# The third phase's front worked sequence by sequence up to keys and queries, the second group's front moved behind the first units, and later loads held back

### What does this kernel compute?

```python
x = x + _L0_ffn_ref(...)      # phase 2 leaves two expert rows for each token; phase 3 gathers and adds them
x = x + _L1_attn_ref(_layernorm(x), mask, Wq, Wk, Wv, gq, bq, gk, bk, Wo, bo)
x = x + _L1_xattn_ref(_layernorm(x), ctx_1024, ctx_1024, W_proj, b_proj)
x = x + _L1_ffn_ref(_layernorm(x), weight, bias, delta_w, delta_act)

def _L1_attn_ref(x, ...):                 # H = 16 heads of 8 features
    q, k, v = heads(x @ Wq.T), heads(x @ Wk.T), heads(x @ Wv.T)
    q, k = _layernorm(q, gq, bq), _layernorm(k, gk, bk)   # over the 8 features of a head
    scores = where(causal, q @ k.T, -1e30)
    return merge(softmax(scores) @ v) @ Wo.T + bo
```

### What was edited?

- Group 0 (FRONT, PARTS, PART_AT): each sequence has its own statistics, power, scaling, transpose, projection and copies. The norm of keys and queries is done in three parts: sequence 0, sequence 1, sequences 2 and 3. Unit 0 follows part 0; parts 1 and 2 and their transposes stand in slots -3 to 5.
- A transpose fill now holds the 16 heads of one sequence (quads of one sequence), for all groups, and not four heads of four sequences; waits for free buffers become per sequence.
- Group 1: gathers in slots -9 to -5 and not -33 to -26; sums, norm, transpose, projection (two sequences per fill, through bank 7), values and square in slots -1 to 5 and not -24 to -14; norm of keys and queries in slots 5 to 6; transposes in slots 7 to 13.
- Loads of x for group 2 and everything behind them on the sync queue wait until group 1's gathers have landed.
- Gathers and first sums of group 2 stand one slot later.

```diff
 SELF_BY_SLOT = {
-    1: {"load": -43, **{f"gather{k}": k - 33 for k in range(2 * GS)},
-        "sum0": -24, "sum1": -23, "sum2": -22, "sum3": -21, "stat0": -21, "stat1": -21, "nm": -19, "xn0": -19, "xn1": -19,
-        "dxt": -18, "bias": -18, "qk0": -17, "qk1": -16, "qk2": -15, "qk3": -14, "square": -14, "v": -17, "reduce": -1,
-        "guess": 0, "inv0": 0, "inv1": 1, "inv2": 1, "kn": 2, "qn": 2,
-        "kt0": 2, "qt0": 3, "kt1": 4, "qt1": 5, "kt2": 6, "qt2": 7, "kt3": 7, "qt3": 8},
+    0: {**{name: None for name in ("stat0", "stat1", "nm", "xn0", "xn1", "dxt", "qk0", "qk1", "qk2", "qk3", "square", "v",
+                                   "reduce", "guess", "inv0", "inv1", "inv2", "kn", "qn", "qt0")},
+        "load": -44, **{f"gather{k}": at for k, at in enumerate((-16, -16, -15, -15, -11, -11, -10, -10))},
+        "sum0": -12, "sum1": -11, "sum2": -10, "sum3": -6, "bias": -3,
+        "kt0": -5, "kt1": 0, "qt1": 1, "kt2": 2, "qt2": 2, "kt3": 4, "qt3": 5},
+    1: {"load": -43, **{f"gather{k}": at for k, at in enumerate((-9, -9, -8, -8, -7, -7, -5, -5))},
+        "sum0": -1, "sum1": 0, "sum2": 0, "sum3": 1, "stat0": 1, "stat1": 1, "nm": 2, "xn0": 2, "xn1": 2,
+        "dxt": 3, "bias": 7, "qk0": None, "qk1": None, "qk2": None, "qk3": None, "qp0": 3, "qp1": 4, "square": 4, "v": 5,
+        "reduce": 5, "guess": 5, "inv0": 5, "inv1": 6, "inv2": 6, "kn": 6, "qn": 6,
+        "kt0": 7, "qt0": 7, "kt1": 8, "qt1": 8, "kt2": 9, "qt2": 11, "kt3": 12, "qt3": 13},
...
+FRONT = {"pow": (-12, -11, -10, -6), "nm": (-11, -10, -8, -4), "dx": (-10, -9, -7, -3), "qkv": (-9, -8, -6, -2)}
+PARTS = ((0, 1), (1, 2), (2, 4))
+PART_AT = ({"square": -9, "reduce": -9, "guess": -9, "inv0": -8, "inv1": -7, "inv2": -7, "kn": -7, "qn": -7},
+           {"square": -8, "reduce": -3, "guess": -3, "inv0": -3, "inv1": -2, "inv2": 0, "kn": 0, "qn": 0},
+           {"square": -2, "reduce": 1, "guess": 1, "inv0": 1, "inv1": 2, "inv2": 2, "kn": 2, "qn": 2})
...
                     if g is not None:
+                        if g == 2:
+
+                            sp.wait_ge(S["in_ya3"], 64)
...
+                    for b in range(GS):
+                        if s == FRONT["pow"][b]:
+                            ln_pow(pool, 0, b, b + 1, "d_ve", b + 1, "d_rs")
...
-                    if s == SELF["qk0"]:
-                        pe.wait_ge(S["h7_read"], filled("dxt", 0))
-                        for b in range(GS):
+                    for b in range(GS):
+                        if s == FRONT["qkv"][b]:
+                            pe.wait_ge(S["p_dx_read"], b + 1)
                             nc.tensor.matmul(P[:, b, 0:384], xTd[:, b * T:(b + 1) * T], wD[:, :], start=True,
                                              stop=True).then_inc(S["p_qkv"], 1)
...
-                    if s == SELF["kt0"]:
-                        pe.wait_ge(S["p_qkv_read"], GS + 1)
-                        pe.wait_ge(S["qk_read"], qk_before[s])
-                        pe.wait_ge(S["d_qkn"], 2)
-                        for a in range(4):
-                            turn(P[:, a, :], quads(kS, a)).then_inc(S["p_kt"], 1)
-                            if a == 3:
-                                pe.wait_ge(S["p_kt_read"], 1)
-                            turn(P[:, (4 + a) % 7, :], quads(qS[:, 0], a)).then_inc(S["p_qt"], 1)
...
+                    for b in range(GS):
+                        g = self_at(s, f"kt{b}")
+                        if g is not None:
+                            bank7_free(f"kt{b}", g)
+                            pe.wait_ge(S["d_qkn"], 2 * part_of(g, b) + 1)
+                            turn(bank7, quads(kS[:, b])).then_inc(S["h7"], 1)
+                            if (g, b) == (0, 0):
+                                pe.wait_ge(S["d_qkn"], 2)
+                                turn(P[:, 6, :], quads(qS[:, 0, 0])).then_inc(S["p_qt"], 1)
```

More of the change, by code:

```diff
@@ L88 @@
         "guess": -18, "inv0": -18, "inv1": -16, "inv2": -15, "kn": -14, "qn": -13,
[1 row of a table removed]
[1 row of a table added]
 SELF_BY_SLOT = {
-    1: {"load": -43, **{f"gather{k}": k - 33 for k in range(2 * GS)},
[4 rows of a table removed]
-    2: {**{f"gather{k}": k // 2 for k in range(2 * GS)},
[1 row of a table removed]
+    0: {**{name: None for name in ("stat0", "stat1", "nm", "xn0", "xn1", "dxt", "qk0", "qk1", "qk2", "qk3", "square", "v",
[4 more added lines that the diff above has]
+    1: {"load": -43, **{f"gather{k}": at for k, at in enumerate((-9, -9, -8, -8, -7, -7, -5, -5))},
[4 rows of a table added]
+    2: {**{f"gather{k}": 1 + k // 2 for k in range(2 * GS)},
[1 row of a table added]
         "dxt": 10, "bias": 10, "qk0": 11, "qk1": 12, "qk2": 13, "qk3": 14, "square": 14, "v": 12, "reduce": 15,
@@ L125, in self_at, with part_at, part_of @@
     for g, start in enumerate(SELF_AT):
-        if slot == SELF_BY_SLOT.get(g, {}).get(name, start + SELF[name]):
-            return g
-    return None
+        offset = SELF[name]
+        if slot == SELF_BY_SLOT.get(g, {}).get(name, None if offset is None else start + offset):
+            return g
+    return None
+def part_at(slot, name):
+    for c, (lo, hi) in enumerate(PARTS):
+        if slot == PART_AT[c][name]:
+            return c, 0, lo, hi
+    g = self_at(slot, name)
+    return g and (part_of(g, 0), g, 0, GS)
+def part_of(g, b):
+    return g + len(PARTS) - 1 if g else [lo <= b < hi for lo, hi in PARTS].index(True)
 def local_at(slot, name):
@@ L1558, in pass_of, with norms @@
                 return u // 2
+            def norms(g):
+                return GS + g
             def sync_program(sp):
@@ L1699, in tensor_program @@
                         else:
[L1700 to L1701 removed]
+                            pe.wait_ge(S["p_qkv_read"], 4)
                         for k in range(2):
@@ L1707, in tensor_program @@
                             pe.wait_ge(S[f"in_kt{g % 2}"], 16 * 4 * GS * (g // 2 + 1))
-                        elif g:
-                            pe.wait_ge(S["h7_read"], max(filled(f"{name}{2 * r + 1}", g) for name in ("kt", "qt")))
+                        elif s:
+                            pe.wait_ge(S["h7_read"], max(filled(f"{name}{b}", g) for name in ("kt", "qt")
+                                                         if (name, b, g) != ("qt", 0, 0)))
+                        else:
+                            pe.wait_ge(S["h7_read"], filled("kt0", 0))
+                            pe.wait_ge(S["p_qt_read"], 1)
                     if 0 <= u < UNITS_H:
@@ L1713, in tensor_program @@
                             pe.wait_ge(S["h_exp"], u)
+                        else:
+                            pe.wait_ge(S["p_qkv_read"], 2 * GS)
                     for j in (0, 2):
@@ L1744, in tensor_program @@
                         else:
-                            pe.wait_ge(S["p_qkv_read"], GS + 1)
+                            pe.wait_ge(S["p_qkv_read"], 2 * b + 2)
                         v = vE if local else vD[:, g % 2]
@@ L1811, in tensor_program @@
                         turn(bank7, xnD).then_inc(S["h7"], 1)
+                    for k in range(2):
+                        g = self_at(s, f"qp{k}")
+                        if g is not None:
+                            bank7_free(f"qp{k}", g)
+                            pe.wait_ge(S["h7_read"], filled("dxt", g))
+                            for b in (2 * k, 2 * k + 1):
+                                m = nc.tensor.matmul(bank7[:, b % 2 * 256:b % 2 * 256 + 256], xTd[:, b * T:(b + 1) * T],
+                                                     wD[:, 0:256], start=True, stop=True)
+                            m.then_inc(S["h7"], 1)
                     g = self_at(s, "v")
@@ L1819, in tensor_program @@
                         m.then_inc(S["h7"], 1)
[L1820 to L1830, removed]
+                    for b in range(GS):
+                        g = self_at(s, f"kt{b}")
+                        if g is not None:
+                            bank7_free(f"kt{b}", g)
[4 more added lines that the diff above has]
+                                turn(P[:, 6, :], quads(qS[:, 0, 0])).then_inc(S["p_qt"], 1)
+                        g = self_at(s, f"qt{b}")
+                        if g is not None:
+                            bank7_free(f"qt{b}", g)
+                            pe.wait_ge(S["d_qkn"], 2 * part_of(g, b) + 2)
+                            turn(bank7, quads(qS[:, g % 2, b])).then_inc(S["h7"], 1)
                     for b in range(GS):
@@ L1857, in scalar_program @@
                 for s in range(FIRST_H, LAST_H):
-                    if s == SELF["qk0"]:
-                        for b in range(GS):
+                    for b in range(GS):
+                        if s == FRONT["qkv"][b]:
                             act.wait_ge(S["p_qkv"], b + 1)
                             nc.scalar.copy(qkv[:, 0, b, :], P[:, b, 0:256]).then_inc(S["p_qkv_read"], 1)
[L1862 to L1868, removed]
+                    part = part_at(s, "square")
```

(109 more changed lines are left out.)

32 lines of the change are left out of this document (17 added, 15 removed), and 4 rows, old and new, of tables (SELF, SELF_BY_SLOT).

### Where does the old version spend its time?

One profiled execution on the slowest core, in us unless ns is written; L12 is line 12 of the kernel. 1 busy time (PEld: TensorE's weight loads), 2 busy tenths in 40 slices (PEclk: granted clock), 3 DMA queues, 4 the chain that ended last, 5 costly groups with the idle time before them and its releaser, 6 DMA issues. The chain is left out here.

```text
span 1624.6 us, 42834 instructions
## 1 busy us (share of the span) xinstructions
PE 1412.8 (87%) x15385; PEld 1052.7 (65%) x15385; DVE 1209.1 (74%) x2815; ACT 1117.3 (69%) x2833; POOL 577.0 (36%) x620
## 2 busy tenths in 40 slices
PE   2358999999999999999966999369999999999995
PEld 0125777777777767777755888346667767776663
DVE  3999789898988888866555655356778898887665
ACT  1127988888888888999943656236667777777653
POOL 0011424343524343313025000426546656544452
PEclk9999999999999999999988999769999999999997
DMA  6743231423232131100122222500000110000000
GB/s 176 159 96 78 53 86 47 106 52 79 66 79 60 44 89 47 66 21 15 60 74 64 58 62 60 108 8 25 10 22 12 36 37 10 22 22 2 22 9 14
DMA packets 78012, 87.56 MB, mean 54 GB/s; under 512 B 11120, under 2 KB 67312, under 8 KB 73328
## 3 DMA queue, kind: packets, MB, share of 16 engines
q1 hardware_dynamic: 70192, 72.58, 18.0%
q0 software_dynamic: 4096, 8.40, 1.9%
q10 hardware_dynamic: 3520, 3.84, 0.7%
HBM read 66.97 MB, written 17.83 MB: 52 GB/s over the span
## 5 line engine op out<-in xcount | busy, mean ns | idle before, releaser
L866 ACT ACTIVATE pr<-P,nm 128x256 f32<-128x256 f32 x512 | 237.3, 489 | 3.2 <-DVE nm L1016 3.2
L1875 ACT ACTIVATE et<-P 128x1024 f32<-128x1024 f32 x128 | 131.1, 1024 | 104.1 <-PE P L1691 103.8
L1016 DVE TENSOR_REDUCE nm<-P 128x4 f32<-128x1024 f32 x128 | 156.4, 1222 | 51.4 <-PE P L667 51.2
L850 ACT COPY ptS<-P 128x512 f32<-128x512 f32 x256 | 136.5, 584 | 27.3 <-PE P L681 26.8
L297 POOL TENSOR_TENSOR rstd<-ve,mhalf 128x4 f32<-128x4 f32 (+2 forms) x80 | 75.6, 946 | 218.0 <-DVE ve L292 217.7
L681 PE MATMUL P<-ident,pr 128*128 128x128 f32 x1024 | 139.3, 279 | 8.7 <-issue 6.6
L841 ACT ACTIVATE pr<-pr,ri 128x256 f32<-128x256 f32 x256 | 118.7, 522 | 36.9 <-DVE pr L1007 36.2
L665 PE MATMUL P<-kt_w,qt_b 64*128 64x128 f32 x1024 | 126.8, 309 | 2.8 <-ACT pr L866 2.7
L681 PEld LDWEIGHTS P<-ident,pr 128*128 128x128 f32 x1024 | 109.8, 141 | 25.3 <-issue 12.8
L580 POOL TENSOR_TENSOR kv_w<-kv_w,r_w1h 128x512 f32<-128x512 f32 x48 | 61.0, 1271 | 164.2 <-DVE pr L1007 164.2
L586 POOL TENSOR_TENSOR kv_w<-kv_w,mixing 128x512 f32<-128x512 f32 x48 | 61.1, 1272 | 154.0 <-DVE pr L1007 154.0
(11 more groups left out here) (317 smaller groups left out, 4180.6 us busy)
## 6 DMA issues: line engine op xcount, KB each, us to landing
kv_w<-scr_v SPq DMA_DIRECT2D x16, 1024.0 KB, 8.0
r_w1h<-scr_r SPq DMA_DIRECT2D x16, 1024.0 KB, 10.7
xt<-scr_xs SPq DMA_DIRECT2D x71, 64.0 KB, 1.8
scr_ys<-yt SPq DMA_DIRECT2D x71, 64.0 KB, 1.5
x<-in_x SPq DMA_DIRECT2D x8, 256.0 KB, 9.8
scr_v<-mixing SPq DMA_DIRECT2D x8, 256.0 KB, 2.0
scr_r<-mixing SPq DMA_DIRECT2D x8, 256.0 KB, 2.0
xb<-in_x SPq DMA_DIRECT2D x8, 256.0 KB, 4.5
```

Of the source, the lines that this page charges most:

```text
L850: nc.scalar.copy(ptS[:, i % 2, kb * 512:(kb + 1) * 512], P[:, 4 + kb, :])\
L866: e = nc.scalar.activation(pr[:, s % 3, h * KEYS:(h + 1) * KEYS], scores(s)[:, h // 2, (h % 2) * KEYS:(h % 2 + 1) * KEYS], ACT.Exp, bias=n ...
L1016: nc.vector.tensor_reduce(nm[:, s % 3, 0:4].rearrange("p (a h) -> p a h", a=2), scores(s).rearrange("p a (h k) -> p a h k", k=KEYS), AX.X, ...
L1875: nc.scalar.activation(et[:, u % 4, :, :, :], scoresT, ACT.Exp).then_inc(S["h_exp"], 1)
```

### What were the times without the change?

| | us |
|---|---|
| time, median of 3 | 1630.55 |
| the profiled execution | 1626.34 |
| its span in the profile | 1624.6 |
| TensorE busy in the span | 1412.8 (87%) |
| VectorE busy | 1209.1 (74%) |
| ScalarE busy | 1117.3 (69%) |
| TensorE busy, 1030 to 1050 us | 0.00 |
| TensorE busy, 1050 to 1060 us | 3.35 |

### Faster or slower?

Change in run time: -0.25%.

| | before | after |
|---|---|---|
| time, median of 15 runs each | 1628.96 us | 1625.31 us |
| range of the runs | 1625.73 to 1631.55 | 1620.24 to 1629.94 |
| ratio to before, 95% interval | | 0.9975 (0.9965 to 0.9986) |
| the profiled execution | 1626.34 us | 1629.94 us |
| its span | 1624.6 us | 1628.2 us |

The change gains 3.65 us. The profiled execution after is the slowest of its fifteen, and its third phase begins 2.9 us later in the span than before, though nothing ahead of it was changed; so stages are counted here from the phase's first instructions (the ScalarE table load, 1033.21 and 1036.15 us).

What follows compares the result with a forecast made beforehand. The prediction held that no engine's work bounds the third phase's start, which waits cold on one chain. 22 us gained by unit 0's earlier start less 11 given back among the units is 11 us: 1619.5 us, between 1610 and 1628.

Steps and rivals of the forecast that it cites:

- the work moved among the units: Slots 0 to 13: group 1's norm and projection and most of group 0's transposes, charged 11 us given back.
- The start of unit 0: Front of the third phase: unit 0's first matmul about 22 us earlier, near 1061 and not 1083.26.
- that chain: Third phase's cold start, from group 0's last gather (issued 1042.75 us) through its sum (1050.71) to unit 0's first matmul (1083.26).
- The last sequence's power: GpSimd, ahead of unit 0: stands behind six gathers of group 1, about 7.5 us, done near 1058.
- The collision of loads with gathers: Front of the third phase: context loads in flight cost about 5 us of the last gather's wait, taken off by the change.
- extra waits in order: Slots 0 to 13: moved work partly at full clock but with added waits in order, within the 11 us charge.
- the row it charged from: Stretch that held most of the moved work: TensorE 12.32 us busy at clock 0.67, ScalarE 9.03, VectorE 7.79.
- slower rival: First sixteen units: 6.3 us each in place of 4.36, costing 31 us against 22 gained, about 1639 us; slower 0.07.

### Why was the prediction off?

The prediction had the kernel 11 us faster, at 1619.5 us: unit 0 (a unit is eight heads of one sequence) would start 22 us earlier, and the work moved among the units would give 11 us back. The gain was 3.65 us, a third of that, and 1625.31 us lies inside its range of 1610 to 1628.

**The start of unit 0: the right path, a little small.** The prediction followed the new order and had unit 0 start 22 us earlier in the trace, near 1061. It started at 1060.04, and that this is so near is in part luck: the third phase began 2.9 us later in this execution. Counted from the phase's start the first matmul of unit 0 came 26.2 us earlier (23.9 and not 50.1 us) and its score maximum 24.8 us earlier (27.4 and not 52.2 us). Two parts of that chain had a number. The last sequence's power (its inverse root, on GpSimd) behind six gathers of the next group, forecast near 1058, ended at 1057.13. The collision of loads with gathers was priced at about 5 us; with the loads issued at once again in the changed kernel, unit 0 came 8.2 us later and the kernel took 1632.77 us and not 1625.31. Gathers took 5.4 and 6.6 us (medians) to land before the change, 3.4 and 3.8 in that run and 2.6 with the loads held back.

**The work moved among the units: mis-sized, and this is the step that failed.** The prediction put it as "I charge 11 us for it", for group 1's norm and projection and most of group 0's transposes, which now stand in slots 0 to 13. The first sixteen units took 96.1 us and not 69.8 in the profiled executions, 26.3 us more, and by the medians about 21 us were given back (24.8 less 3.65). The charge was read from one stretch's busy time, with "extra waits in order" named but given no number of their own. It was work in strict order on four engines, much of it at half speed. From unit 0's first matmul to unit 16's maximum the changed kernel's profiled execution took 27.7 us more: 5.8 us of more work, 11.4 us of TensorE at half speed and 10.4 us of TensorE idle. This split is an estimate from the busy times.

**The main cause of the small gain** is that the first sixteen units, which now also carry the roots, scaling and transposes of group 0's last three sequences, run slower by about what unit 0 starts sooner: 26.3 us in the profiled executions and about 21 by the medians, against 24.8 us. Which part of the moved work does it was shown by a kernel with group 1's sums, norm and projection back ahead of unit 0 and all else as changed. It took 1637.91 us, 9 us more than before the change, with unit 0 8.0 us sooner and sixteen units at 90.1 us. So 20.3 of the 26.3 us do not come from group 1's front. They come with group 0 finished in parts and the later scaling and transposes of group 1, and the largest part of that is TensorE idle: from unit 0's first matmul the same estimate gives 21.7 us more than before the change, 11.8 of them idle, 7.4 half speed and 2.4 more work. In that kernel TensorE waited 8.0 us in three waits for keys that VectorE had yet to scale; before the change that was one wait of 1.4 us. Group 1's front itself adds 6.0 us to the units and brings unit 0 16.8 us forward, a net gain of 12.6 us by medians. This part of the change pays, and so do the held-back loads (7.5 us).

**The waits among the units.** With 18 root instructions of VectorE left out (4.4 us by their usual durations, 7.6 as they ran in the changed kernel's trace) the kernel took 1621.71 us, 3.6 us less, and executions of the same mean granted clock differ by about as much. So VectorE's steps in that order do set part of the time; the intervals of the two kernels overlap a little, which leaves the size rough. Moving only sequence 1's last steps one slot earlier and one pair of transposes one slot later left the time at 1625.94 us, since the wait turned up at unit 4, which came 13.0 us after unit 3 and not 7.5. VectorE has little room in this stretch: it is 9.20 of 10 us busy at 1070 to 1080 and 9.48 of 10 at 1100 to 1110, though some 3 us of the latter are two instructions held up beside GpSimd (last section).

**Half speed.** The prediction read a granted clock of 0.67 in the row it charged from and gave low clock weight only in its slower rival. The trace shows the granted clock at 0.50 (1.2 GHz) from 1058.5 to 1092.3 us, through units 0 to 3, and again from 1113 to 1122.9; before the change it was 0.50 in the units only from 1087.4 to 1100.5. Ahead of the long stretch TensorE had been about half busy, 5.55 of 10 us at 1050 to 1060, and waits of 2.29 and 3.20 us lie inside it. With matmuls of no use in those gaps the clock was 0.83 to 1.00 over 1060 to 1090, sixteen units took 87.5 us, and the median fell by 3.4 us to 1621.95, with intervals that touch. The same in the kernel before gave 2.5 us, but there it kept the clock up only ahead of unit 0: among the units it was still 0.50 for 12.9 us, against 13.1 without. Among the changed kernel's fifteen executions the mean granted clock goes from 0.961 at a span of 1628.2 us to 0.969 at 1618.5 us. The Trainium skill, TensorE: Matmul & The Clock Gate, section "What's actually happening", has the array's clock set by how busy TensorE has recently been, and the point of change varying from run to run; the spread of the runs agrees. The profiled execution was at the slow end of this, so a typical run probably loses less than 11.4 us.

**The slower rival** (sixteen units at 6.3 us each, 1639 us) named the mechanism that was at work, low clock and strict order, and overstated it: they took 6.0 us each in the profiled execution and, with 21 us given back, about 5.7 by the medians. It would have charged 31 us and made the kernel slower. The loss lay between the prediction's 11 and its 31.

By place, 8.7 of the 20.3 us fall up to unit 5's maximum, where the last parts of group 0 stand, and 11.6 between those of units 5 and 14, where group 1's norm and transposes stand. What stays open is how they divide by cause, since no run put either back alone, and how much of half speed would remain if TensorE's waits were gone.

### What carries over to other kernels?

Work moved from an idle front into a running pipeline is not charged at its busy time. Price it as a chain: which engine's program order it enters, what stands behind it there, whether that engine is already nine tenths busy, and at what clock TensorE will be when it arrives from a thinly used front. Judge a front in its parts: here keeping other loads off its gathers and putting a whole second group behind the first units paid (7.5 and 12.6 us), while group 0 started sequence by sequence, with the transposes of groups 0 and 1 finished among the units, brought unit 0 only 8.0 us forward, the held-back loads included, and made the next sixteen units 20.3 us longer.

### What did the runs show of the hardware?

Some short VectorE instructions last as long as a GpSimd instruction beside them. From the timeline after:

```profile
1059.00 1.94 DVE L359 SCALAR_TENSOR_TENSOR hn<-hn 128x32 f32<-128x32 f32 x1
...
1059.61 1.27 POOL L1660 TENSOR_TENSOR xh<-xh,bias 128x512 f32<-128x512 f32 x1
...
1106.24 1.85 DVE L358 TENSOR_TENSOR hn<-hn 128x128 f32<-128x128 f32 x1
...
1106.83 1.11 POOL L1648 TENSOR_SCALAR_AFFINE_SELECT et<-et 128x1024 f32<-128x1024 f32 x1
```

The first takes 0.19 us elsewhere and ends at 1060.94, 0.06 us behind GpSimd's bias sum (1060.88); the second takes 0.29 us elsewhere and ends at 1108.09, 0.15 us behind the mask of the scores (1107.94). The Trainium skill, SBUF — State Buffer, section "SBUF: two separate sides", says that GpSimd and a VectorE instruction with two SBUF inputs take one port pair in turn and hold it for the whole instruction. Both rows are of that kind, and their ends agree. By that section the one that starts first has the pair; the VectorE rows start 0.6 us ahead of the GpSimd rows and still waited, which these rows do not explain (spans on GpSimd are rough). No run here took GpSimd's work out of the units, so what it costs the sixteen units is not measured.
